# An attention kernel: values product issued in two parts, reads of turned tiles moved between engines

**Trace summary.** One profiled execution on the slowest core, in us unless ns is written; L12 is line 12 of the kernel. 1 busy time (PEld: TensorE's weight loads), 2 busy tenths in 40 slices (PEclk: granted clock), 3 DMA queues, 4 the chain that ended last, 5 costly groups with the idle time before them and its releaser, 6 DMA issues.

```text
span 1923.0 us, 31558 instructions
## 1 busy us (share of the span) xinstructions
PE 1802.6 (94%) x11848; PEld 1022.8 (53%) x11864; DVE 1374.0 (71%) x2104; ACT 1088.8 (57%) x2062; POOL 298.7 (16%) x245
## 2 busy tenths in 40 slices
PE   6998999999999999998888899999999999999997
PEld 5873333333333333333555555555555546888886
DVE  6878888888898888881776677888888743333343
ACT  3320777777777777777333165666666654333332
POOL 5443000000000000000211256000000002344433
PEclk9995999999999999999999689999999989999999
DMA  6594344445333333300679774765747401121110
GB/s 243 202 285 86 42 58 59 56 60 84 51 51 54 51 51 51 51 18 7 209 250 287 174 125 76 92 96 79 87 72 94 65 10 47 48 84 44 44 44 22
DMA packets 176570, 173.42 MB, mean 90 GB/s; under 512 B 80076, under 2 KB 132828, under 8 KB 174396
## 3 DMA queue, kind: packets, MB, share of 16 engines
q1 hardware_dynamic: 172860, 164.09, 42.9%
q0 software_dynamic: 1648, 5.13, 1.1%
q10 hardware_dynamic: 1936, 2.50, 0.4%
HBM read 98.85 MB, written 71.30 MB: 88 GB/s over the span
## 4 chain that ended last, share of the span: by engine, by line
PE 76%; ACT 10%; DVE 8%; issue 3%; DMA 1%; POOL 1%; SPq 1%; POOLq 0%; DVEq 0%; ACTq 0%
PE a_o_ps L943 21%; PE a_s L918 18%; ACT a_p L772 9%; PE a_ring L894 8%; PE g_gate_ps L1900 5%; PE g_down_ps L1939 5%; PE g_up_ps L1900 5%; PE r_pair_ps L536 4%; DVE rmax L812 3%; PE a_s L864 2%; PE r_v_ps L523 1%; PE f_row_ps L1460 1%; PE a_ring L864 1%; PE a_ring L931 1%; DMA q<-negmax 1%
## 5 line engine op out<-in xcount | busy, mean ns | idle before, releaser
L772 ACT ACTIVATE a_p<-a_s 128x512 f32<-128x512 f32 (+1 forms) x1632 | 846.4, 596 | 355.7 <-PE a_s L918 323.2
L812 DVE TENSOR_REDUCE rmax<-a_ring 128x1 f32<-128x1024 f32 (+3 forms) x944 | 872.4, 964 | 143.0 <-PE a_ring L894 123.0
L943 PE MATMUL a_o_ps<-a_p,v 128*32 128x512 f32 (+3 forms) x3584 | 437.3, 567 | 1.1 <-ACT a_p L772 1.0
L894 PE MATMUL a_ring<-k,q 62*128 62x512 f32 (+3 forms) x896 | 352.6, 470 | 16.1 <-DVE rmax L812 15.7
L918 PE MATMUL a_s<-q,k 64*128 64x512 f32 (+3 forms) x1132 | 345.8, 400 | 18.0 <-ACT a_p L772 8.7
L894 PE MATMUL a_ring<-a_k,a_q 62*128 62x512 f32 (+3 forms) x896 | 329.5, 439 | 8.8 <-DVE rmax L812 8.5
L918 PE MATMUL a_s<-a_q,a_k 64*128 64x512 f32 (+3 forms) x1044 | 309.5, 390 | 18.7 <-ACT a_p L772 12.3
L918 PEld LDWEIGHTS a_s<-q,k 64*128 64x128 f32 x1132 | 177.7, 191 | 211.1 <-ACT a_p L772 188.0
L918 PEld LDWEIGHTS a_s<-a_q,a_k 64*128 64x128 f32 x1044 | 160.1, 187 | 187.3 <-ACT a_p L772 169.8
L894 PEld LDWEIGHTS a_ring<-k,q 62*128 62x128 f32 x896 | 161.2, 203 | 56.6 <-DVE rmax L812 39.2
L894 PEld LDWEIGHTS a_ring<-a_k,a_q 62*128 62x128 f32 x896 | 147.9, 185 | 29.2 <-DVE rmax L812 12.3
(11 more groups left out here) (201 smaller groups left out, 2282.3 us busy)
## 6 DMA issues: line engine op xcount, KB each, us to landing
v<-v_scr SPq DMA_DIRECT2D x64, 256.0 KB, 12.5
q<-q_scr SPq DMA_DIRECT2D x108, 128.0 KB, 7.1
k<-k_scr SPq DMA_DIRECT2D x54, 256.0 KB, 9.1
a_q<-q_scr SPq DMA_DIRECT2D x96, 128.0 KB, 7.3
a_k<-k_scr SPq DMA_DIRECT2D x48, 256.0 KB, 9.3
v_scr<-r_v SPq DMA_DIRECT2D x8, 1024.0 KB, 4.6
q_scr<-r_parts SPq DMA_DIRECT2D x16, 512.0 KB, 4.9
k_scr<-r_parts SPq DMA_DIRECT2D x16, 512.0 KB, 2.9
```

Of the source, the lines that this page charges most:

```text
L772: nc.scalar.activation(probs[j % 2][:, h:h + heads, lo:hi], s_ps[n % SB][:, 0:heads * (hi - lo)].rearrange("p (n w) -> p n w", n=heads), A ...
L812: nc.vector.tensor_reduce(out, scores, AX.X, ALU.max).then_inc(ring_free, 1)
L894: last = nc.tensor.matmul(ps[:, bank, at:at + hi - lo], q[rows, qt // CT, h + i, qt % CT * P:(qt % CT + 1) * P], k[rows, h + i, lo:hi], st ...
L943: last = nc.tensor.matmul(o_ps[h * VW:(h + 1) * VW, lo:CH], va[g % VSETS][:, kt, h, :], probs[j % 2][:, h, lo:CH], start=kt == 0, stop=kt ...
```

**Starting point.**

- median of 3 executions: 1921.09 us (1919.08 to 1921.36)
- profiled execution: 1924.91 us, span 1923.0 us
- TensorE / VectorE / ScalarE / GpSimd busy: 94% / 71% / 57% / 16%
- stretch 440 to 690 us (first attention): of 250 us: TensorE 236.54, VectorE 223.86, ScalarE 190.80, GpSimd 0.00
- stretch 1290 to 1480 us (second attention): of 190 us: TensorE 186.24, VectorE 155.29, ScalarE 126.89, GpSimd 0.00
- mean granted TensorE clock: 0.967; 1.00 in both stretches

**Computes.**

```python
# first
attn  = einsum('bhqd,bhkd->bhqk', q, k) * Dh**-0.5
probs = softmax(attn, axis=-1)
out   = einsum('bhqk,bhkd->bqhd', probs, v) @ out_w.T + out_b
x = x + layernorm(out)
# second: rmsnorm(x), causal attention, mod = 0.1 * tanh(attn @ A)
gate_pre = h @ W_in_base.T + mod * (h @ A) @ B
x = x + layernorm(x + (silu(gate_pre) * (h @ W_up_base.T)) @ W_down.T)
```

**Patch.** The turned maxima and the turned outputs are copied out of the ring by ScalarE into SBUF, between exponentials. GpSimd splits the maxima (the sign now comes from rows of -1 in the keys instead of +1) and multiplies the outputs by the reciprocal, which VectorE takes from SBUF. The ring has two counters of freed slots in place of one. In the first attention the values product of a tile is issued as two products of 256 queries, after the second and after the fourth head. GpSimd's preparation of later weights is cut into portions between these tasks.

```diff
 def split(g, c):                                   # on GpSimd
+    whole, hi, lo = max_parts[c][:, 1, :].bitcast(F32), max_parts[c][:, 0, :], max_parts[c][:, 1, :]
+    pool.wait_ge(*read[turn_number(g, c)])
+    nc.gpsimd.tensor_copy(hi, whole).then_inc(split_done, 1)
+    pool.wait_ge(split_done, n + 1)
+    nc.gpsimd.tensor_tensor(lo, whole, hi.bitcast(F32), ALU.subtract).then_inc(split_done, 1)
 def divide(g, c):                                  # on GpSimd
+    pool.wait_ge(rden_done, HALVES * g + c + 1)
+    nc.gpsimd.tensor_tensor(o_out[c][:], o_t[:, :, 0:HD], rden[c][:].unsqueeze(2).to_broadcast(...), ALU.mult).then_inc(divided, 1)
...
 def copy_turned(kind, g, c):                       # on ScalarE
+    act.wait_ge(ring_full, number + 1)
+    if kind == "turn":
+        nc.scalar.copy(max_parts[c][:, 1, :].bitcast(F32), bank_of(number)[0:GH * CT, 0, 0:P]).then_inc(turned_free, 1)
+    else:
+        nc.scalar.copy(o_sb[c][:], bank_of(number)[:, 0, :]).then_inc(turned_free, 1)
...
-            def negate(g, c, number):              # on VectorE
-                nc.vector.tensor_scalar(neg_max[c][:, 0, :], ps, -1.0, None, ALU.mult)
-                nc.vector.scalar_tensor_tensor(neg_max[c][:, 1, :], ps, -1.0, neg_max[c][:, 0, :].bitcast(F32), ALU.mult, ALU.subtract)
-            def divide(g, c, number):
-                nc.vector.reciprocal(rden[c][:], o_t[:, :, HD])
-                nc.vector.tensor_tensor(o_out[c][:], o_t[:, :, 0:HD], rden[c][:]...to_broadcast(...), ALU.mult)
+            def invert(g, c):
+                nc.vector.reciprocal(rden[c][:], o_t[:, :, HD]).then_inc(rden_done, 1)
...
                 for h in range(GH):
-                    last = nc.tensor.matmul(o_ps[...][..., lo:CH], va[...], probs[j % 2][:, h, lo:CH], ...)
+                    last = nc.tensor.matmul(o_ps[...][..., lo:hi], va[...], probs[j % 2][:, h, lo:hi], ...)
...
                         for h in range(GH):
-                            if h == GH - 1:
+                            make_next(heads)
+                            if g + 1 < GROUPS:
+                                make_maximum()
+                            if h % 2:
+                                part = h // 2 * (CH // 2)
                                 for step in before:
-                                    weigh(*step)
+                                    weigh(*step, (part, part + CH // 2))
...
-                            make_next(heads)
-                            if g + 1 < GROUPS and (c or kt or h):
-                                make_maximum()
```

More of the change, by code:

```diff
@@ L108, in build @@
         p.row_max = [p.sb(f"rmax{j}", [P, HALVES, GH, CT]) for j in range(2)]
-        p.neg_max = [p.sb(f"negmax{c}", [GH * CT, 2, P], F32R) for c in range(HALVES)]
+        p.max_parts = [p.sb(f"maxparts{c}", [GH * CT, 2, P], F32R) for c in range(HALVES)]
         p.o_sb = [p.sb(f"o{c}", [P, CH]) for c in range(HALVES)]
@@ L587, in attention @@
         o_ps = p.ps(f"a{layer}_o_ps", [P, CH], ctx)
-        rows_clear = sem("rows_clear")
         ring_full, ring_free = sem("ring_full"), sem("ring_free")
         rest_done = sem("rest_done") if causal else None
-        neg_hi_done, neg_in = sem("neg_hi_done"), [sem(f"neg_in{c}") for c in range(HALVES)]
+        split_done, placed = sem("split_done"), [sem(f"placed{c}") for c in range(HALVES)]
         s_full, exp_done, pv_done = sem("s_full"), sem("exp_done"), sem("pv_done")
-        o_copied, rden_done, ones_in = sem("o_copied"), sem("rden_done"), sem("ones_in")
+        o_copied, divided, rden_done = sem("o_copied"), sem("divided"), sem("rden_done")
+        turned_free = sem("turned_free")
         stored = [sem(f"stored{c}") for c in range(HALVES)]
@@ L676, in attention @@
         first_ring.insert(len(units_of(0)) + 1, ("turn", 0, 0))
[L677 to L687, removed]
+        ring_number, turn_after = {}, {}
+        read = []
+        taken = copied = 0
+        for where in [-1] + halves:
+            for entry in first_ring if where == -1 else sum(ring_of(*where), []):
+                ring_number[where, entry] = len(read)
+                if entry[0] in ("turn", "out"):
+                    copied += 1
+                    read.append((turned_free, copied))
+                else:
+                    taken += 1
+                    read.append((ring_free, taken))
                     if entry[0] == "max":
-                        turn_after[g + 1, c] = n_ring
-        last_out = n_ring
+                        c = entry[1] // CT
+                        turn_after[0 if where == -1 else where[0] + 1, c] = taken
+        last_out = len(read)
+        read.append((ring_free, taken + 1))
         front_number = {entry[1]: n for (where, entry), n in ring_number.items() if entry[0] == "front"}
@@ L708, in attention, with turn_number, out_number @@
                 step_end[g, c, kt] = len(piece_number)
+        def turn_number(g, c):
+            where = -1 if (g, c) == halves[0] else (g - 1, 1) if c == 0 else (g, 0)
+            return ring_number[where, ("turn", g, c)]
+        def out_number(g, c):
+            return ring_number[(g + 1, 0) if c else (g, 1), ("out", g, c)]
         def steps_until(g, c):
@@ L720, in place_max @@
                         sp.dma_start(q[base + SROWS + j:base + SROWS + j + 1, c, :, :].bitcast(F32).rearrange("o h (t q) -> o (h t) q", q=P),
-                                     neg_max[c][:, j, :].bitcast(F32)).then_inc(neg_in[c], 16)
+                                     max_parts[c][:, j, :].bitcast(F32)).then_inc(placed[c], 16)
             def store(g, c):
-                at = ((g + 1, 0) if c else (g, 1), ("out", g, c))
-                sp.wait_ge(ring_free, (ring_number[at] if at in ring_number else last_out) + 1)
+                if (g, c) != halves[-1]:
+                    sp.wait_ge(divided, HALVES * g + c + 1)
+                else:
+                    sp.wait_ge(*read[last_out])
                 sp.dma_start(att_scr[g, c * CH:(c + 1) * CH, :].rearrange("(t p) c -> p t c", p=P),
@@ L730, in _ @@
             before.buffers(sp)
-            sp.wait_ge(rows_clear, 2)
-            set_ones(p, sp, ks[1], ones_in)
+            sp.wait_ge(p.rows_clear, 2 * (layer + 2))
+            set_ones(p, sp, ks[1], p.ones_in)
             load_qk(p, sp, layer, 2, qs[1], ks[1])
@@ L758, in _, with split, divide, exps @@
             before.buffers(pool)
-            clear_rows(p, qs[1], ks[1], rows_clear)
-            behind.prepare(pool)
+            def split(g, c):
+                whole, hi, lo = max_parts[c][:, 1, :].bitcast(F32), max_parts[c][:, 0, :], max_parts[c][:, 1, :]
+                n = 2 * (HALVES * g + c)
+                pool.wait_ge(*read[turn_number(g, c)])
+                nc.gpsimd.tensor_copy(hi, whole).then_inc(split_done, 1)
+                pool.wait_ge(split_done, n + 1)
+                nc.gpsimd.tensor_tensor(lo, whole, hi.bitcast(F32), ALU.subtract).then_inc(split_done, 1)
+            def divide(g, c):
+                o_t = o_sb[c][:].rearrange("p (n c) -> p n c", c=VW)
+                pool.wait_ge(rden_done, HALVES * g + c + 1)
+                if g:
+                    pool.wait_ge(stored[c], 16 * g)
+                nc.gpsimd.tensor_tensor(o_out[c][:], o_t[:, :, 0:HD], rden[c][:].unsqueeze(2).to_broadcast([P, CT * GH, HD]),
+                                        ALU.mult).then_inc(divided, 1)
+            clear_rows(p, qs[1], ks[1], p.rows_clear)
+            split(0, 0)
+            portions = behind.prepare(pool)
+            for g, c in halves:
+                for kind, *of in sum(ring_of(g, c), []):
+                    if kind == "turn":
+                        split(*of)
+                    elif kind == "out":
+                        divide(*of)
+                if c:
+                    next(portions, None)
+            assert next(portions, None) is None
         @block.scalar
         def _(act):
-            def exps(g, c, kt):
+            def exps(g, c, kt, between=None):
                 j = step_number[g, c, kt]
@@ L767, in exps @@
                     act.wait_ge(pv_done, j - 1)
-                for piece in pieces_of(g, kt, c):
+                for i, piece in enumerate(pieces_of(g, kt, c)):
                     _, h, heads, lo, hi = piece
@@ L773, in exps, with copy_turned @@
                                          ACT.Exp, scale=SCALE).then_inc(exp_done, 1)
+                    if between and i == between[0]:
+                        copy_turned(*between[1:])
+            def copy_turned(kind, g, c):
+                number = turn_number(g, c) if kind == "turn" else out_number(g, c)
+                act.wait_ge(ring_full, number + 1)
+                if kind == "turn":
+                    if g:
+                        act.wait_ge(placed[c], 32 * g)
+                    nc.scalar.copy(max_parts[c][:, 1, :].bitcast(F32), bank_of(number)[0:GH * CT, 0, 0:P]).then_inc(turned_free, 1)
+                else:
```

(47 more changed lines are left out.)

61 lines of the change are left out of this document (24 added, 37 removed).

**Predicted.** Nothing saturated in the first attention; a loop of waits sets the tile. Tiles 1.6 us plus moves 0.3 give 1.9 in each of 30 halves, 57 us, less 3 for ScalarE waits: 1867 us, between 1838 and 1900.

**Outcome.** New time over old: 0.9882, so faster.

The changed kernel took 1899.9 us (median of 4 executions, 1898.82 to 1902.57) against 1920.2 us before (4 executions, 1919.08 to 1921.36): 20.3 us less by the medians. The recorded ratio, 0.9882 with a 95% interval of 0.9859 to 0.9904, puts it at 1.2%, about 23 us. The forecast was 53 us less.

The account below looks back on a forecast made before the run.

Parts of the forecast that it names:

- the loop of waits: First attention: engines waiting in turn set the 2.60 us key tile; the values product in two parts opens this.
- the new tile: First attention: about 2.4 us a key tile, VectorE and TensorE almost level, 0.2 saved a tile, 1.6 a half.
- 0.92 + 0.2 for the pairs: TensorE, first attention tile: four score pairs at 0.23 us add 0.92, with 0.2 allowed for extra turns between product kinds.
- 1.23 for the two half products: TensorE, first attention tile: two half values products of 0.62 us each take 1.23, for 1.06 before.
- the turned tiles: First attention: turned maxima and outputs cost 1.5 us a half outside the tiles; reads moved to ScalarE return perhaps 0.3.
- Within 5 us of no change: Second attention: TensorE keeps its order, 97% busy there, so its time changes by under 5 us.
- The way to the other side: First attention switches cost TensorE 0.3 us more, tile 2.7; preparation delays second attention's maxima; about 1945 us; slower 0.06.
- GpSimd's longer preparation: Second attention, part of the slower case: it holds up the placing of maxima; no separate size given.

**Why the prediction was right in direction and wrong in size.**

**The main cause of the gain is TensorE's new order, by cutting the values product in two.** With that order alone, VectorE left to its old work, the kernel took 1900.8 us against 1922.6 for the kernel before, measured beside it (ratio 0.989); the full change had a ratio of 0.988. With the moves to ScalarE and GpSimd alone it took 1920.6 us, a ratio of 0.998 whose interval touches 1. In the first attention a half of 512 queries (timed between the starts of its turned maxima) went from 22.44 to 21.76 us with the full change, to 21.75 with the order alone, and to 22.47 with the moves alone.

**Right: the loop of waits.** The forecast read that nothing was saturated and that TensorE and ScalarE waited for each other in a loop: the last head's scores behind the whole values product, their exponential ahead of the next tile's third scores, those ahead of the next values product. With the moves alone the waits of 0.40 us (TensorE's weight load) and 0.55 us (ScalarE) stood as before in a key tile. Issuing the whole product after the second head didn't help: four pairs in a row run into three banks, and the tile grew to 2.66 us. Cut in two, it took 2.46. The busy shares would have misled here: TensorE was busy 95% of the stretch from 440 to 690 us before (236.54 of 250) and 99% after (247.19). The Trainium skill, Perfetto Trace Analysis, section "Identifying the Most-Contended Engine", says that the matmul busy share is not a good measure of how close a kernel is to the limit, because pipelined instructions look smaller in the trace. Here too it is a poor measure, but it errs the other way: 95% stands beside a tile of 2.60 us in which TensorE's weight load waits 0.40.

**Roughly right: the new tile.** The forecast said about 2.4 us, "VectorE and TensorE almost level", and it is 2.46. The terms were off both ways. A half product takes 0.57 us from issue to the next pair, not the 0.62 of its busy time. But no pair passes at 0.23 us any more: that was the spacing of two pairs in the middle of a run, and with only two pairs between products one takes 0.33 to the next and 0.33 to the product. TensorE's tile is 2 x (0.33 + 0.33 + 0.57) = 2.46. The forecast's 0.92 + 0.2 for the pairs measured 1.32, and its 1.23 for the two half products measured 1.14. VectorE's 2.44 is level with it, but TensorE binds: in the changed kernel with each reduction over half of the keys (0.69 instead of 1.22 us) half a tile stayed at 1.23 to 1.24. Over eight tiles this term lost 0.5 of the 1.6 us that the forecast saved. The Trainium skill, Perfetto Trace Analysis, section "Matmuls", says that larger matmuls are more efficient than smaller ones. The trace agrees on the price, 1.14 us in two parts for 1.00 in one; it was worth paying, since it removed TensorE's wait of 0.40 in each tile.

**Wrong, and the step that failed: the turned tiles.** The forecast took the 1.5 us of a half outside its eight tiles for the price of reads that hold VectorE and a ring slot, and had the moves to ScalarE return 0.3 of it. By the measured halves it was 22.44 - 8 x 2.60 = 1.6, and it grew to 21.76 - 8 x 2.46 = 2.1. What grew is the turning of the maxima. Before, it lengthened its tile by 0.43 us (3.03 instead of 2.60); now it lengthens its half tile by 0.85 (from 1.23 to 2.08, 538.53 to 540.61), and the half tile behind it, with ScalarE's copy of the old outputs, by 0.16. The turned outputs cost 1.13 us a half before, 0.53 of it a wait of TensorE for VectorE, and 1.02 now (from 1.23 to 2.25, 521.49 to 523.74). Together that is 1.56 before and 2.03 now. The wait of 0.53 in the kernel before, behind the turned outputs:

```profile
531.26 0.66 PE L931 MATMUL a_ring<-ident,o 128*128 128x128 f32 x4
...
532.45 0.50 PE L894 MATMUL a_ring<-k,q 62*128 62x512 f32 x1 [0.53 <-DVE rmax L812]
```

Most of the 2.03, 1.65 us, is TensorE's own sequence: a score product that runs alone for 0.43 us ahead of each turned tile, and the transposes, 0.59 us for the outputs and 0.20 for the maxima. Nothing hides it any more: with each output turned twice TensorE had 0.43 us more to do, and a half took 0.43 longer. The ring in PSUM has a smaller part. With half of each reduction, the step with the turned maxima fell from 2.08 to 1.87 us and a half from 21.76 to 21.54, so 0.2 us of a half is TensorE's wait for VectorE to leave a slot, as the forecast had it. And when the turned tiles were issued ahead of a pair of score products, so as not to part it, a half took 21.82: the next products then waited for slots. What the moves relieved was none of this. They took 17.6 us of work in 360 off VectorE (343.2 to 325.6), but not the reduction that holds the slot, and a half took 21.75 us without them and 21.76 with them. That the growth comes from losing the old waits, into which part of the turning used to fall, fits these numbers but was not tried by itself.

In sum, the forecast was 1.9 us a half, of which 1.6 by the tiles and 0.3 by the moves. Measured was 0.68, of which 1.1 by the tiles and -0.4 by what lies outside them. Over 30 halves that is 57 us against 20, and the 31 intervals of the first attention gave 20.9. So of the 1.2 us a half that was missing, 0.5 is the tile's and 0.7 the turned tiles'.

**The rest.** "Within 5 us of no change" for the second attention was right in size: 3.1 us less between its first and last turned maxima. (TensorE's share there, 97% in the forecast, is 98% by the stretch in the table of before, 186.24 of 190 us.) It is a sum of two opposite things that the forecast didn't have. In its steady part a group of two halves got 0.21 us longer (30.17 to 30.38), with the moves alone too (30.38) and not with the order alone (30.17). In the 300 us from 1150 to 1450 TensorE has ten new waits of 0.25 us for ScalarE's copy of a turned output, but its waits for exponentials fell from twenty (4.3 us) to ten (2.8 us). That makes 1.0 us more for ten groups, half of what they got longer; the other half is open. The first groups were shorter by more than that, in the kernel with the moves alone as well (six intervals: 103.8 us before, 97.8 after, 96.8 with the moves alone, 101.2 with the order alone). Whether the cutting of GpSimd's preparation does it wasn't tried. The 4.9 us between the attentions is open too. Order alone and moves alone, which both have the new loop in the last group, show 6.1 and 5.8 less than before, and the whole product after the second head only 0.4 less. That points at the divided product there, but two other kernels with it (half of each reduction, outputs turned twice) show only 2.9 and 2.8 less, and no run isolates it.

**The way to the other side** (each switch between kinds of product 0.3 us dearer than allowed, a tile of 2.7) didn't happen. All switches together cost about 0.2 us a tile more than allowed, less 0.1 for the cheaper halves. GpSimd's longer preparation, its other part, held nothing up that showed in the time of the second attention.

**What to carry to other kernels.**

When every engine of a steady stage idles a little in each step, follow the waits around once: a long instruction group may stand in the loop of waits, and cutting it so that the next short piece can go between its parts opens the loop even though the parts cost more than the whole. Then add up the newly binding engine's whole sequence by start-to-start times from a stretch with the same neighbours, the rare steps included: what used to fall into its waits may now cost its full length. Work taken off an engine that is nearly level buys nothing if what the others wait for is another of its instructions: here the slot of the ring in PSUM was held by the reductions, and the moves took away everything but them. Test such a bundle by its parts.

**What the runs showed of the hardware that was not expected.**

- The spacing of two equal pairs of score products depends on what stands around them: 0.23 us in the middle of a run of pairs (522.46 to 522.69 before), 0.33 when the first of them follows a values product, 0.33 from the second pair to a values product.
- Two engines can be within 1% of each other in a tile (VectorE 2.44, TensorE 2.46 us), and one of them can be relieved of 5% of the stage (17.6 us of 360) without effect on the time of a half (21.75 and 21.76 us).
- Four transposes of 128x128 in float32 took 0.59 us from issue to the next product, and eight 1.02, so about 0.11 us each with 0.16 once.
- The last stretch, mostly the feed-forward, followed the granted clock: 360.3 us at 0.99, 365.9 at 0.98, 370.9 and 372.0 at 0.95. The spread of 11.7 us is over half of the gain studied here, so totals of single executions said less than the intervals in the first attention, where the clock was 1.00 from 440 to 800 us.
